# A state product of three f32r products, and a sum of squares of one column

## The diff under test

The state product takes rounded (f32r) and residual parts of B (`bhi`, `blo`) and of the decayed x (`xdhi`, `xdlo`) and is three f32r products into one bank. B's parts are made by VectorE, the copy and one subtraction more; `xdhi` is a copy on ScalarE, in slot 0 behind the gated y of the slot before and in the slots 1 to 5 ahead of it; `xdlo` is a subtraction on GpSimd behind `xdtd`. `xdtd` has one buffer in place of two. The sum of squares multiplies by one column of ones in place of 128, and `sq2` is gone: the squares are added in place, so ScalarE's Square waits for the end of the additions of the slot before.

```diff
--- before.py
+++ after.py
@@ -90,21 +90,23 @@
         seg = sb("seg", [P, 2, HH, P])
         cdec = sb("cdec", [P, 2, HH, P])
         xdt = sb("xdt", [P, 2, HC])
-        xdtd = sb("xdtd", [P, 2, HC])
+        xdtd = sb("xdtd", [P, HC])
+        xdhi = sb("xdhi", [P, HC], F32R)
+        xdlo = sb("xdlo", [P, HC], F32R)
         state = sb("state", [P, 2, HC])
-        btok = sb("btok", [P, 2, P])
+        bhi = sb("bhi", [P, 2, P], F32R)
+        blo = sb("blo", [P, 2, P], F32R)
         dend = sb("dend", [P, 2, HH])
         cend = sb("cend", [P, 2, HH])
         yhi = sb("yhi", [P, HT, P], F32R)
         ylo = sb("ylo", [P, HT, P], F32R)
         ysq = sb("ysq", [P, HT, P])
         sqs = sb("sqs", [P, P])
-        sq2 = sb("sq2", [P, 2, P])
         ms, rstd = sb("ms", [P, 1]), sb("rstd", [P, 1])
         mhalf = sb("mhalf", [P, U])
-        const = sb("const", [P, 3 * P + 1])
-        ident, tri, ones, a_col = (const[:, 0:P], const[:, P:2 * P], const[:, 2 * P:3 * P],
-                                   const[:, 3 * P:3 * P + 1])
+        const = sb("const", [P, 2 * P + 2])
+        ident, tri, one, a_col = (const[:, 0:P], const[:, P:2 * P], const[:, 2 * P:2 * P + 1],
+                                  const[:, 2 * P + 1:2 * P + 2])
         dtb = sb("dtb", [P, 1])
         scl = sb("scl", [P, 4])
         start = sb("start", [P, 16])
@@ -144,7 +146,7 @@
         proj_ps = [bank(f"proj_ps{i}") for i in range(RING)]
         xT_ps, misc_ps, y_ps, st_ps, out_ps = (bank(n) for n in ("xT_ps", "misc_ps", "y_ps", "st_ps", "out_ps"))
         input_ps = (st_ps, out_ps, y_ps, xT_ps)
-        scores_ps, btok_ps, sq_ps = misc_ps[:, 0:P], misc_ps[:, P:2 * P], xT_ps[:, 0:P]
+        scores_ps, btok_ps, sq_ps = misc_ps[:, 0:P], misc_ps[:, P:2 * P], xT_ps[:, 0:1]
 
 
         const_ld, wdt_ld, scale_ld = sem("const_ld"), sem("wdt_ld"), sem("scale_ld")
@@ -482,7 +484,7 @@
                 pe.wait_ge(sq_sum, sl.s * U + sl.k // 2 + 1)
                 if sl.q0 < NSLOT - 2:
                     pe.wait_ge(xdt_up, sl.n() + 3)
-                pe.matmul(sq_ps, sqs[:], ones, start=True, stop=True).then_inc(sq_mm, 1)
+                pe.matmul(sq_ps, sqs[:], one, start=True, stop=True).then_inc(sq_mm, 1)
 
             def prepare(sl):
                 hf, u, p = sl.k % 2, sl.k // 2, sl.par
@@ -500,7 +502,7 @@
                 if hf == 0:
                     if sl.q0 > 0:
                         pe.wait_ge(seg_up, sl.n())
-                        pe.wait_ge(btok_up, sl.s * U + u)
+                        pe.wait_ge(b_lo, sl.s * U + u)
                     pe.transpose(btok_ps, bc[p][:, 0, tok], ident)
                     pe.matmul(scores_ps, bc[p][:, 0, tok], bc[p][:, 1, tok], start=True, stop=True).then_inc(scores_mm, 1)
 
@@ -526,11 +528,13 @@
                                              cdec[:, r, h], start=False, stop=True)
                 last.then_inc(y_mm, 1)
                 if leaves(sl):
-                    pe.wait_ge(xdtd_up, n_leave(sl) + 1)
-                    pe.wait_ge(btok_up, sl.s * U + sl.k // 2 + 1)
+                    pe.wait_ge(xd_lo, n_leave(sl) + 1)
+                    pe.wait_ge(b_lo, sl.s * U + sl.k // 2 + 1)
                     if sl.q0 > 0:
                         pe.wait_ge(st_up, n_leave(sl))
-                    pe.matmul(st_ps[:], btok[:, sl.k // 2 % 2], xdtd[:, r], start=True, stop=True).then_inc(st_mm, 1)
+                    c = sl.k // 2 % 2
+                    split3(st_ps[:], lambda _: bhi[:, c], lambda _: blo[:, c], lambda _: xdhi[:], lambda _: xdlo[:],
+                           1, True, True).then_inc(st_mm, 1)
 
             def turn(f):
 
@@ -655,8 +659,17 @@
                 act.wait_ge(y_gated, START + sl.n() + 1)
                 act.wait_ge(out_mm, START + sl.n())
                 act.activation(yhi[:], v, ACT.Copy).then_inc(y_hi, 1)
-                act.wait_ge(sq_part, START + sl.n())
+                if sl.q0 > 0:
+                    if sl.k % 2 == 1:
+                        act.wait_ge(sq_half, 2 * (sl.s * U + sl.k // 2) + 1)
+                    else:
+                        act.wait_ge(sq_sum, sl.s * U + sl.k // 2)
                 act.activation(ysq[:], v, ACT.Square).then_inc(y_sq, 1)
+
+            def decayed_hi(sl):
+                act.wait_ge(xdtd_up, n_leave(sl) + 1)
+                act.wait_ge(st_mm, n_leave(sl))
+                act.activation(xdhi[:], xdtd[:], ACT.Copy).then_inc(xd_hi, 1)
 
             def chunk_decays(sl):
                 r = sl.k % 2
@@ -712,8 +725,12 @@
                 if sl.next and decays_first:
                     chunk_decays(sl.at(1))
                     decays(sl.at(1))
+                if sl.cur and leaves(sl) and decays_first:
+                    decayed_hi(sl)
                 if sl.prev:
                     gated(sl.at(-1))
+                if sl.cur and leaves(sl) and not decays_first:
+                    decayed_hi(sl)
                 if sl.next and not decays_first:
                     chunk_decays(sl.at(1))
                 feed_forward(sl, None, turn, None)
@@ -798,10 +815,12 @@
                 r = sl.k % 2
                 pool.wait_ge(xdt_up, sl.n() + 1)
                 pool.wait_ge(dend_exp, n_leave(sl) + 1)
-                if sl.q0 >= 2:
-                    pool.wait_ge(st_mm, n_leave(sl) - 1 if sl.k >= 2 else LEAVE * sl.s)
-                pool.tensor_tensor(heads(xdtd[:, r]), heads(xdt[:, r]), dend[:, r].unsqueeze(2).to_broadcast([P, HH, HD]),
+                if sl.q0 > 0:
+                    pool.wait_ge(xd_lo, n_leave(sl))
+                pool.tensor_tensor(heads(xdtd[:]), heads(xdt[:, r]), dend[:, r].unsqueeze(2).to_broadcast([P, HH, HD]),
                                    ALU.mult).then_inc(xdtd_up, 1)
+                pool.wait_ge(xd_hi, n_leave(sl) + 1)
+                pool.tensor_tensor(xdlo[:], xdtd[:], xdhi[:].bitcast(F32), ALU.subtract).then_inc(xd_lo, 1)
 
             def squares(sl):
 
@@ -811,14 +830,14 @@
                 else:
                     pool.wait_ge(sq_half, 2 * u + 1)
                 pool.wait_ge(y_sq, START + sl.n() + 1)
-                pool.tensor_tensor(sq2[:], ysq[:, 0:2], ysq[:, 2:4], ALU.add).then_inc(sq_part, 1)
+                pool.tensor_tensor(ysq[:, 0:2], ysq[:, 0:2], ysq[:, 2:4], ALU.add).then_inc(sq_part, 1)
                 pool.wait_ge(sq_part, START + sl.n() + 1)
                 if hf == 0:
-                    pool.tensor_tensor(sqs[:], sq2[:, 0], sq2[:, 1], ALU.add).then_inc(sq_half, 1)
+                    pool.tensor_tensor(sqs[:], ysq[:, 0], ysq[:, 1], ALU.add).then_inc(sq_half, 1)
                 else:
-                    pool.tensor_tensor(sqs[:], sqs[:], sq2[:, 0], ALU.add).then_inc(sq_half, 1)
+                    pool.tensor_tensor(sqs[:], sqs[:], ysq[:, 0], ALU.add).then_inc(sq_half, 1)
                     pool.wait_ge(sq_half, 2 * u + 2)
-                    pool.tensor_tensor(sqs[:], sqs[:], sq2[:, 1], ALU.add).then_inc(sq_sum, 1)
+                    pool.tensor_tensor(sqs[:], sqs[:], ysq[:, 1], ALU.add).then_inc(sq_sum, 1)
 
             def slot(sl):
                 if sl.next:
@@ -1061,7 +1080,10 @@
                 dve.wait_ge(scores_mm, START + sl.s * U + sl.k // 2 + 1)
                 if sl.q0 >= 2:
                     dve.wait_ge(y_mm, sl.n() - 1)
-                dve.tensor_copy(btok[:, sl.k // 2 % 2], btok_ps).then_inc(btok_up, 1)
+                c = sl.k // 2 % 2
+                dve.tensor_copy(bhi[:, c], btok_ps).then_inc(b_hi, 1)
+                dve.wait_ge(b_hi, sl.s * U + sl.k // 2 + 1)
+                dve.tensor_tensor(blo[:, c], btok_ps, bhi[:, c].bitcast(F32), ALU.subtract).then_inc(b_lo, 1)
 
             def times_scores(sl):
                 r = sl.k % 2
@@ -1074,7 +1096,7 @@
                 u = sl.s * U + sl.k // 2
                 dve.wait_ge(sq_mm, START + u + 1)
                 dve.wait_ge(acc_up, START + u)
-                dve.tensor_scalar(ms[:], sq_ps[:, 0:1], 1.0 / GC, EPS, ALU.mult, ALU.add).then_inc(ms_up, 1)
+                dve.tensor_scalar(ms[:], sq_ps, 1.0 / GC, EPS, ALU.mult, ALU.add).then_inc(ms_up, 1)
 
             def add_out(sl):
 
```

More of the change, by code:

```diff
@@ L168, in build @@
         o_hi, o_lo = sem("o_hi"), sem("o_lo")
-        x_tr, scores_mm, btok_up, xdt_up, xdtd_up = (sem("x_tr"), sem("scores_mm"), sem("btok_up"),
-                                                     sem("xdt_up"), sem("xdtd_up"))
+        x_tr, scores_mm, xdt_up, xdtd_up = sem("x_tr"), sem("scores_mm"), sem("xdt_up"), sem("xdtd_up")
+        b_hi, b_lo, xd_hi, xd_lo = sem("b_hi"), sem("b_lo"), sem("xd_hi"), sem("xd_lo")
         seg_masked, seg_exp, cdec_exp, dend_arg, dend_exp, cend_up, seg_up, cdec_up = (
@@ L1146 @@
     nw = f(L0_attn_norm_w).reshape(G, XT, P).transpose(0, 2, 1)
-    const = np.concatenate([np.eye(P), np.triu(np.ones((P, P))), np.ones((P, P)), -np.arange(1.0, NH + 1)[:, None]],
+    const = np.concatenate([np.eye(P), np.triu(np.ones((P, P))), np.ones((P, 1)), -np.arange(1.0, NH + 1)[:, None]],
```

## The computation

```python
xdt = xc * dtc[..., None]
decay_states = jnp.exp(cs[..., -1:] - cs)
states = jnp.einsum('bclhn,bchl,bclhp->bchpn', Bc, decay_states, xdt)
...
yg_g = yg.reshape(Bsz, S, NG, GROUP)
rstd = jax.lax.rsqrt(jnp.mean(jnp.square(yg_g), axis=-1, keepdims=True) + EPS)
```

## The kernel as it stood

| what | value |
|---|---|
| median of 3 runs | 1697.96 us (1695.5 to 1698.32) |
| profiled execution | 1701.98 us, span 1700.2 us |
| TensorE busy | 1626.4 us (96%) |
| VectorE busy | 1410.4 us (83%) |
| ScalarE busy | 1169.2 us (69%) |
| GpSimd busy | 1027.1 us (60%) |
| share of TensorE in the chain that ended last | 78% |
| state product, matmul instructions | 192, mean 646 ns |
| sum of squares, matmul instructions | 128, mean 301 ns |
| granted clock, mean | 0.986 |

### One profiled run, no edit

How to read it: one execution, slowest core, us unless ns; L and a number is a source line. 1 busy time by engine, 2 the same in 40 slices (tenths; PEclk the granted TensorE clock), 3 DMA queues, 4 the chain that set the end, 5 groups by cost and what they waited for, 6 DMA issues and landing times.

```text
span 1700.2 us, 32046 instructions
## 1 busy us (share of the span) xinstructions
PE 1626.4 (96%) x9812; PEld 1291.3 (76%) x9812; DVE 1410.4 (83%) x2055; ACT 1169.2 (69%) x2255; POOL 1027.1 (60%) x1039
## 2 busy tenths in 40 slices
PE   5989999999999999999999999999999999999888
PEld 4767878678777877777787877868777787877666
DVE  5769797887979889795978979788897979889696
ACT  3486867667676676767667686766868577686752
POOL 2357576566755676664766666566675666667452
PEclk9999999999999999999999999999999999999999
DMA  3563233334233342424333333333333333333221
GB/s 117 151 163 107 99 120 109 121 102 137 89 102 126 102 137 89 139 93 152 131 102 120 105 121 112 103 119 97 129 112 109 104 111 124 103 130 106 77 98 38
DMA packets 104710, 191.48 MB, mean 113 GB/s; under 512 B 28496, under 2 KB 31696, under 8 KB 104016
## 3 DMA queue, kind: packets, MB, share of 16 engines
q1 hardware_dynamic: 104528, 189.26, 34.8%
HBM read 183.45 MB, written 5.77 MB: 111 GB/s over the span
## 4 chain that ended last, share of the span: by engine, by line
PE 78%; DVE 7%; ACT 6%; issue 5%; POOL 2%; DMA 1%; SPq 0%; DVEq 0%; ACTq 0%; POOLq 0%
PE proj_ps L402 40%; PE out_ps L402 18%; PE y_ps L520 6%; PE y_ps L525 4%; PE st_ps L533 4%; PE xT_ps L498 3%; ACT seg L678 3%; DVE olo L1027 2%; DVE xs L973 1%; PE xT_ps L485 1%; DVE seg L1070 1%; PE misc_ps L505 1%; ACT ysq L659 1%; POOL sq L814 1%; ACT yhi L657 1%
## 5 line engine op out<-in xcount | busy, mean ns | idle before, releaser
L754 POOL TENSOR_TENSOR wlo<-wraw,whi 128x512 fp32r<-128x512 f32 x288 | 367.0, 1292 | 264.9 <-ACT whi L603 264.9
L402 PE MATMUL proj_ps<-hThi,whi 128*128 128x512 f32 x1152 | 465.3, 404 | 11.4 <-POOL wlo L754 4.6
L402 PE MATMUL proj_ps<-hThi,wlo 128*128 128x512 f32 x1152 | 453.3, 394 | 0.0
L402 PE MATMUL proj_ps<-hTlo,whi 128*128 128x512 f32 x1152 | 451.8, 392 | 0.0
L678 ACT ACTIVATE seg<-seg,dtcs 128x128 f32<-128x128 f32 x1024 | 313.2, 389 | 88.8 <-POOL seg L786 88.8
L814 POOL TENSOR_TENSOR sq<-ysq 128x256 f32<-128x256 f32 x128 | 114.4, 894 | 333.8 <-ACT ysq L659 333.8
L973 DVE SCALAR_TENSOR_TENSOR xs<-proj_ps,par,xs 128x511 f32<-128x511 f32 (+2 forms) x384 | 286.2, 746 | 18.9 <-ACT xs L629 9.8
L402 PEld LDWEIGHTS proj_ps<-hThi,whi 128*128 128x128 f32 x1152 | 218.4, 190 | 57.3 <-POOL wlo L754 6.7
L402 PEld LDWEIGHTS proj_ps<-hThi,wlo 128*128 128x128 f32 x1152 | 217.9, 189 | 48.1
L402 PEld LDWEIGHTS proj_ps<-hTlo,whi 128*128 128x128 f32 x1152 | 218.8, 190 | 42.7 <-issue 0.2
L402 PE MATMUL out_ps<-ohi,yhi 128*128 128x512 f32 x512 | 229.2, 448 | 0.5 <-DVE acc L1084 0.4
(11 more groups left out here) (149 smaller groups left out, 2831.3 us busy)
## 6 DMA issues: line engine op xcount, KB each, us to landing
wraw<-in_w SPq DMA_DIRECT2D x288, 256.0 KB, 3.0
csb<-cs_scratch SPq DMA_DIRECT2D x128, 512.0 KB, 4.2
oraw<-in_ow SPq DMA_DIRECT2D x128, 256.0 KB, 2.7
acc<-in_x SPq DMA_DIRECT2D x2, 1024.0 KB, 6.9
out<-acc SPq DMA_DIRECT2D x8, 256.0 KB, 2.0
hT_scratch<-ohi SPq DMA_DIRECT2D x1, 1024.0 KB, 5.3
hT_scratch<-olo SPq DMA_DIRECT2D x1, 1024.0 KB, 7.2
dtcs_scratch<-gate SPq DMA_DIRECT2D x16, 64.0 KB, 3.6
```

The costliest lines, as they stand in the source:

```text
L402: last = pe.matmul(out, a(kt), m(kt), start=start and kt == 0 and i == 0, stop=stop and kt == n_k - 1 and i == 2)
L754: pool.tensor_tensor(wlo[:, j % RING], wraw[:, j % RING], whi[:, j % RING].bitcast(F32), ALU.subtract).then_inc(w_lo, 1)
```

## A guess before measuring

The prediction took TensorE to set the pace where the change acts, with other engines on the chain around step borders. 26 us taken away less 20 us added gave 6 us gained: 1692 us, range 1676 to 1708 us.

## Measured

Change in run time: +3.8%.

The kernel after takes 1761.99 us (median of four runs, 1758.53 to 1763.81). The kernel before, run beside it, takes 1696.73 us. The ratio is 1.0375, with a 95% interval of 1.0353 to 1.0398: the change costs about 65 us.

A forecast was written before the change was run, and what follows sets the result against it.

The forecast's parts named there:

- 26 us of TensorE's time taken away: On TensorE's chain: 21 us from the state product on some 65 slots and 5 us from the sum of squares.
- 20 us added at the border of two steps: At each of 16 step borders: two ScalarE copies of 0.53 us and one VectorE subtraction of 0.2 us, 20 us.
- in the middle slots they fall into idle time: Middle slots of a step: the added ScalarE copy, GpSimd subtraction and VectorE subtraction were to cost nothing there.
- the 1.3 us of the subtraction: GpSimd's new 128x512 subtraction: estimated at 1.3 us from the 0.72 us of one half that size.
- 0.33 us less with a little taken back: State product on TensorE: 0.69 us for 1.05 us, less a little for an fp32/f32r switch; 21 us on some 65 slots.
- the 5 us counted for it: Sum of squares on TensorE with one column: half of 0.22 us saved, 0.11 us on some 50 of 64 places.
- The way in which it was to end slower: Step borders: three copies, VectorE's subtraction and 0.3 us GpSimd delay, 33 us against 26 us, 1705 us; slower chance 0.25.

## Afterwards

### Why the prediction was wrong

The prediction was 1692 us, 6 us below before, from 26 us of TensorE's time taken away and 20 us added at the border of two steps. The kernel took 1762 us.

**Main cause.** GpSimd's new subtraction, which makes the residual of the decayed x, reads SBUF at the very time when VectorE makes the residual of y from two inputs in SBUF, and the two hold each other up. VectorE's instruction, which the change doesn't touch, went from 0.69 us to between 1.34 and 1.78 us for the y of the slots 0 to 4 of a step (it runs one slot later, in the slots 1 to 5), 88.0 us to 167.8 us over the kernel. All 80 of its instances there began while the subtraction ran. With two memsets in the place of that subtraction, about as long on GpSimd (1.44 us in the mean against 1.55 us) but reading nothing save one column, the kernel took 1718 us in place of 1762 us: 44 of the 65 us. Both engines were relieved by that, but it is VectorE that paces these slots: behind its additions to y of the slots 0 to 4 it is busy 57.1 us of a step before, 62.5 us with the change and 57.2 us with the memsets, and with the change it is idle there for only 2.8 us of 65.3 us. The Trainium skill, "SBUF — State Buffer", in "Who interferes with whom", says that a VectorE instruction with two SBUF inputs contends with a GpSimd instruction that reads SBUF, not with one that only writes it; its "Summary: rules for kernel authors" says that the second one to issue blocks until the first finishes. The traces agree: beside the memsets the same VectorE instruction took 0.69 us, and beside the subtraction it ended 0.55 us after the subtraction did.

**The step that failed: "in the middle slots they fall into idle time".** The prediction priced each added instruction alone, by the row of one of its size (the 1.3 us of the subtraction are right where nothing runs against it, 1.29 us), and set those in the middle slots at nothing because TensorE carried the chain. VectorE had no idle time there either. In the kernel before, its share of the span was 83%, but that is a mean: of the 15.5 us of a step in which it was idle (mean over steps 1 to 14, counted from one of its additions to y to the next), 13.5 us lay behind the additions of the slots 5, 6 and 7, and 2.0 us in all behind those of the slots 0 to 4, where the longer instruction runs. So each of these five distances got longer, by 1.09 to 1.44 us, 6.2 us in a step: 4.7 us for the residual of y and 0.9 us for the new residual of B (0.29 us in every second slot), the rest mostly idle time. And the instruction that grew was an old one, which no row priced.

The trace of the kernel before already held that price. VectorE's residual of the output weights has the size of the residual of y and two inputs in SBUF as well, and took 0.74 to 1.57 us there (least, median, greatest ns):

```profile
L1027 DVE SCALAR_TENSOR_TENSOR olo<-oraw,par,ohi x128: 739/948/1572, 101.5 to 1617.9; 128x512 fp32r<-128x512 f32 x128
```

Of its 128 places, 78 began while an instruction of GpSimd ran on beside them, and 76 of these took over 0.8 us; of the other 50 none did.

**The gain on TensorE.** Three products were to take 0.69 us in place of 1.05 us, or 0.33 us less with a little taken back. They took 0.90 us, 0.15 us less: the first one of them, behind the fp32 scan, is slower than the others (median 499 ns against 393 and 398 ns). The sum of squares took 0.12 us in place of 0.22 us, as forecast, but with that part alone the kernel took 1700.6 us against 1699.1 us: the 5 us counted for it are not there. The state product's shorter time no run measures by itself. Behind slot 5 the distance is 3.3 us shorter, with VectorE's idle time there down by 2.3 us; how much of that TensorE's shorter work gives, and how much VectorE's coming later, no run shows. TensorE's idle time grew by 51 us.

**The cost at the border of two steps.** 20 us were counted for ScalarE's copies and the small VectorE subtraction, all at the border. About 19 us are left when GpSimd reads nothing. That the sizes agree is luck, as the place is not the one forecast, or only in part: in the run with the memsets a step is 1.1 us longer than before, 1.4 us of it behind VectorE's additions to y of the slots 0 to 3 and 1.5 us behind that of slot 4, a middle slot, with 1.8 us given back behind the slots 5 to 7. Behind slot 4 the trace shows the two parts. GpSimd, idle for 0.16 us in 9 us where it had 1.08 us before, ends the mask for ScalarE's exponentials 0.95 us later, and the copy ahead of the rounded y adds 0.59 us. So here, too, work in a middle slot did not fall into idle time. No run took the copy away, so how the rest of the 19 us is shared stays open.

**The way in which it was to end slower.** It was put at 1705 us, through ScalarE's copy, VectorE's own new subtraction and 0.3 us of delay on GpSimd. That GpSimd's instruction could lengthen one of VectorE was in neither case.

**What the loss is not.** TensorE stands idle for the residual of the decayed x, 55.6 us over the kernel, which looks like a cause. With its third product fed from the rounded part, so that this wait was gone, the kernel still took 1760.8 us. Moving ScalarE's copy behind y took the collision off the residual of y and still gave 1774.7 us: GpSimd's program, now later, met other VectorE instructions (the residual of the output weights 134.3 us before, 153.3 us here; the decay of the state 59.0 us and 74.6 us) and TensorE's wait for the residual rose to 111 us. Moving the subtraction behind GpSimd's sums gave 1766.2 us, with 167 us of that wait. So neither of the two other places on GpSimd that were tried is better. A late subtraction without TensorE's wait, and a subtraction on another engine, were not run.

### What to carry to other kernels

A mean share of busy time tells nothing of the slot where work is added: look for the engine's gaps in that slot, and at the distance from slot to slot. In this kernel GpSimd was no free place for an elementwise instruction while VectorE had two inputs in SBUF: price such an instruction by what it does to VectorE's line beside it, which the profile shows as an untouched line that got longer. A line of one size whose times differ by a factor of two, in the trace before, can be the sign that this already happens. To tell such a collision from plain length, put an instruction there that takes as long and reads nothing.

### What the runs showed of the hardware

- The hold-up works both ways: GpSimd's subtraction took 1.27 us where nothing ran against it, and 1.92 us where VectorE's multiplication of the decays was running at its start. GpSimd's first addition of squares, with no change in size, took 0.73 us beside VectorE instructions with one input in PSUM, and 1.19 us when it started under the residual of y.
- VectorE's instructions with one input in PSUM did not change: the multiplication by dt took 0.68 us before and after.
- Memsets of 128x511 in fp32 took 0.52 us each on GpSimd.
- A wait can cost TensorE more than its length: behind two waits of 1.03 and 1.23 us the granted clock was 0.50, and twelve output products took 5.33 us, against 2.86 us two slots later with a granted clock of 1.00. How much of the 65 us comes by way of the clock, no run separates.
